# One-hot selection matrices of the last stage: one compare for each chunk from a table with gaps, in place of one compare for four chunks

## The diff under test

A table of the numbers 0 to 124, in 25 runs of five with a gap of one element behind each, is written once at the start of the last stage. The one-hots of a group of four chunks come from four compares of this table with one number per partition, in place of one compare of two broadcast inputs from SBUF; the signal to TensorE is sent after the fourth. The tail's compare reads the same table. Earlier, in the first sparse sum, L1410 makes its one-hots in this form.

```diff
+        gapL = tabT[:, 5160 - R // 5 * IOW:5160].rearrange("p (a b) -> p a b", b=IOW)[:, :, 0:5]
...
-                e.tensor_scalar(B.S2t[b % 2][:, :], iota_f[:, 0:R], tailD[:, b:b + 1], None, ALU.is_equal).then_inc(g_sel, 1)
+                e.tensor_scalar(B.S2t[b % 2][:, :].rearrange("p (a b) -> p a b", b=5), gapL, tailD[:, b:b + 1], None, ALU.is_equal).then_inc(g_sel, 1)
...
-                e.tensor_tensor(B.S2[hot_group(o) % NHG][:, :].rearrange("p (k f) -> p k f", k=HG),
-                                iota_f[:, 0:R].rearrange("p (o f) -> p o f", o=1).broadcast_to([P, HG, R]),
-                                tab3[:, m:m + HG, 1:2].broadcast_to([P, HG, R]), ALU.is_equal).then_inc(g_sel, 1)
+                S = B.S2[hot_group(o) % NHG]
+                for i in range(HG):
+                    h = e.tensor_scalar(S[:, i * R:(i + 1) * R].rearrange("p (a b) -> p a b", b=5), gapL, tab3[:, m + i, 1:2], None, ALU.is_equal)
+                h.then_inc(g_sel, 1)
...
+                own.done(e.tensor_copy(gapL, iota_f[:, 0:R].rearrange("p (a b) -> p a b", b=5)))
+                e.wait_ge(own.s, own.n)
```

## The computation

```python
def _spmm_plus_eye(rows, cols, vals, X):
    msgs = vals[:, None] * X[cols]
    agg = jax.ops.segment_sum(msgs, rows, num_segments=N)
    return agg + X

support = feature @ W1                       # feature: layer norm of x
out = _spmm_plus_eye(rows, cols, vals, support)
out = _batchnorm_relu(out, gamma, beta)
out = _spmm_plus_eye(rows, cols, vals, out @ W2)
x = x + out
# then, with tokens = layer norm of x, over eight experts e (top 2 of the router's softmax):
    h = jax.nn.gelu(tokens @ w1[e] + b1[e], approximate=False)
    y = h @ w2[e] + b2[e]
    out = out + combine[:, e:e + 1] * y
```

## The kernel as it stood

| | |
|---|---|
| time, median of three | 4248.89 us |
| span of the profiled execution | 4626.6 us |
| TensorE matmul (PE), busy | 3828.6 us, 83% of the span |
| weight load (PEld), busy | 3346.5 us, 72% |
| VectorE (DVE), busy | 3301.2 us, 71% |
| ScalarE (ACT), busy | 2957.3 us, 64% |
| GpSimd (POOL), busy | 2841.5 us, 61% |
| gathers of the last stage, L1550 POOL DMA_INDIRECT G<-h,tabT | x1440, 1461.7 us busy, mean 1015 ns |
| chain that ended last, by engine | PE 54%, DVE 16%, issue 12%, ACT 8% |

### Profiler output for the unedited kernel

How to read it: one execution, slowest core, us unless ns; L and a number is a source line. 1 busy time by engine, 2 the same in 40 slices (tenths; PEclk the granted TensorE clock), 3 DMA queues, 4 the chain that set the end, 5 groups by cost and what they waited for, 6 DMA issues and landing times.

```text
span 4626.6 us, 83922 instructions
## 1 busy us (share of the span) xinstructions
PE 3828.6 (83%) x26914; PEld 3346.5 (72%) x26914; DVE 3301.2 (71%) x8596; ACT 2957.3 (64%) x6463; POOL 2841.5 (61%) x2961
## 2 busy tenths in 40 slices
PE   1688888888789998965688888888888888888888
PEld 1688788778677777744577777777777777777778
DVE  8788888888688888855466666666666666666656
ACT  3688888889777777753455555555555555555555
POOL 0477777767566565646666666666666666666551
PEclk9999999999899999976798998988998989999989
DMA  8788888888799898963333333333333333333221
GB/s 237 278 315 309 310 316 308 304 316 293 272 308 305 296 315 292 311 189 116 93 98 101 107 100 98 106 98 99 108 101 102 106 100 108 102 102 106 79 82 30
DMA packets 308791, 857.91 MB, mean 185 GB/s; under 512 B 47937, under 2 KB 133018, under 8 KB 305852
## 3 DMA queue, kind: packets, MB, share of 16 engines
q0 software_dynamic: 140032, 442.58, 29.1%
q1 hardware_dynamic: 166148, 396.53, 26.8%
q10 hardware_dynamic: 2172, 13.35, 0.8%
HBM read 545.71 MB, written 306.56 MB: 184 GB/s over the span
## 4 chain that ended last, share of the span: by engine, by line
PE 54%; DVE 16%; issue 12%; ACT 8%; another core or an unknown queue 4%; DMA 4%; POOL 2%; SPq 0%; ACTq 0%; DVEq 0%; POOLq 0%
PE ps L1765 11%; PE ps L1744 10%; PE ps L1635 4%; PE ps L1464 3%; PE ps L893 2%; DVE S L1410 2%; PE ps L1639 2%; PE ps L1637 2%; PE ps L894 2%; PE ps L862 2%; DMA L<-msgd 2%; PE ps L851 2%; ACT A L959 2%; DVE low L1414 2%
## 5 line engine op out<-in xcount | busy, mean ns | idle before, releaser
L1550 POOL DMA_INDIRECT G<-h,tabT x1440 | 1461.7, 1015 | 828.8 <-issue 383.3
L1843 ACT ACTIVATE ps<-ps,b1T 128x500 f32<-128x500 f32 (+1 forms) x432 | 266.8, 618 | 780.4 <-remote 462.9
L959 ACT ACTIVATE A<-ps,A 128x256 f32<-128x256 f32 x1728 | 689.4, 510 | 83.1 <-PE ps L894 78.7
L1010 POOL DMA_INDIRECT msgd<-A,tabT x432 | 551.5, 1277 | 285.9 <-ACT A L959 169.8
L1616 ACT ACTIVATE gH<-G,tabT 128x256 fp32r<-128x256 f32 x960 | 449.0, 500 | 186.8 <-remote 64.1
L1994 DVE SCALAR_TENSOR_TENSOR X<-ps,X 125x256 f32<-125x256 f32 x800 | 347.0, 477 | 283.2 <-remote 239.5
L893 PE MATMUL ps<-winH,DT 128*128 128x256 f32 x1728 | 474.2, 306 | 51.8 <-issue 18.5
L1596 DVE SCALAR_TENSOR_TENSOR gL<-G,tabT,gH 128x256 fp32r<-128x256 f32 x960 | 442.3, 479 | 80.7 <-ACT gH L1616 52.8
L894 PE MATMUL ps<-winL,DT 128*128 128x256 f32 x1728 | 437.3, 285 | 0.0
L1637 PE MATMUL ps<-gH,s 128*125 128x256 f32 x1067 | 349.8, 329 | 63.1 <-issue 30.6
L893 PEld LDWEIGHTS ps<-winH,DT 128*128 128x128 f32 x1728 | 333.8, 193 | 60.6 <-issue 37.7
(11 more groups left out here) (333 smaller groups left out, 11094.8 us busy)
## 6 DMA issues: line engine op xcount, KB each, us to landing
L<-msgd SPq DMA_DIRECT2D x400, 520.0 KB, 5.6
A<-sbd SPq DMA_DIRECT2D x54, 861.0 KB
msgd<-A SPq DMA_DIRECT2D x100, 325.0 KB
G<-h,tabT POOLq DMA_INDIRECT x1440
winR<-h SPq DMA_DIRECT2D x108, 128.0 KB
A<-in_x SPq DMA_DIRECT2D x10, 1120.0 KB
h<-A ACTq DMA_DIRECT2D x10, 1120.0 KB
acc<-h SPq DMA_DIRECT2D x10, 1120.0 KB
```

The lines of the kernel that those rows point to most:

```text
L959: e.activation(M[:, n, 0:F], psum[4 + v % 4][:, (n % 2) * F:(n % 2 + 1) * F], ACT.Identity, scale=M[:, n, F + 2:F + 3]).then_inc(evc, 1)
L1010: e.indirect_dma_start(msgd, bass.IndirectOffsetOnAxis(ap=idxI[g % 4][:, t:t + 1], axis=0), msg[g % 3][:, t * 4 * RW:(t + 1) * 4 * RW], No ...
L1550: e.indirect_dma_start(B.G[c % GRL], None, of, bass.IndirectOffsetOnAxis(ap=tab3[:, m, 0:1].bitcast(I32), axis=0)).then_inc(gatl[c % GRL], 16)
```

## Measured

The kernel now needs 1.2% less time.

The changed kernel takes 4201.59 us (median of four runs, 4201.09 to 4206.29), the kernel before, run beside it, 4249.96 us. The ratio is 0.9882, with a 95% interval of 0.9869 to 0.9894: 48 us less, and outside the predicted range of 4218 to 4286 us.

A forecast was written before the change was run, and what follows sets the result against it. The prediction took TensorE to bound the last stage, the only one changed. VectorE's added work, +12 us, and the gathers' released hold, -9 us, summed to +3 us: 4252 us, range 4218 to 4286.

The forecast's parts named there:

- so it is ahead: Last stage: GpSimd often waits for TensorE to free a buffer, 197.2 us behind L1635 alone, so gathers rarely pace it.
- only 9 us of the hold: Last stage: gathers should come sooner only at its start and after a late landing, put at 9 us less.
- its own way to the faster side: Last stage: gathers pace TensorE more than waits show, half of 71 us returns, about 4215 us; faster by over 0.2%: 0.31.
- The 6.6% of the chain: From 3000 to 3500 us: the share of the chain of waits that the prediction took for gathers landing late.
- The size of the hold: Last stage, GpSimd: 1362 gathers at 1.012 us against 0.96 us undisturbed, 71 us excess, most of it to go.
- VectorE's added work: Last stage: four compares take 1.08 us, not 0.67 us; 0.41 us more for 400 groups, 164 us.
- the 12 us set down for this work: Last stage: some 7% of VectorE's added 164 us reach the chain through instructions queued behind the compares, about 12 us.

## Afterwards

### Why the prediction was wrong

**The main cause.** The gathers that GpSimd issues pace the last stage, and the old compare, with two inputs in SBUF, held them up. With the old compare for the groups and only the tail's in the new form the kernel took 4243.41 us; the gathers took 1015 ns in the mean, and 173 of them, which began beside the compare, lost 0.29 us each in the mean, 50 us in all. After the change the mean is 984 ns, the single compares cost the gathers nothing, and the time is 4201.59 us. That the gathers pace the stage is seen in both traces: from 2200 to 4000 us GpSimd is never idle for more than 0.3 us, which lie ahead of every gather. A two-input compare added to the changed kernel brought it to 4284.82 us, a longer one-input compare in the same place only to 4230.02 us: some 50 us for the second input (55 by the medians, 51 by the ratios to the kernel before).

**The step that failed: that GpSimd often waits for TensorE to free a buffer, "so it is ahead".** That rested on 197.2 us of waits in the profiled execution of the kernel before, which took 4626.6 us where the timed runs took 4249 us; in it TensorE was busy for 1485 of the 1700 us from 2300 to 4000 us at a mean granted clock of 0.91, and 198 gathers had over 0.6 us of idle time ahead of them, 440 us in all beyond the usual 0.30 us. In a trace of the old compare that took 4239.5 us TensorE was busy for 1585 of these 1700 us at a mean granted clock of 0.97, and only eight gathers had so much, all before 2130 or after 4040 us. There the idle time that ends with the same matmul is 44.0 us, ScalarE waits 363.2 us for gathers to land, and GpSimd is on the chain of waits with 11.8%. Each gather is followed by 0.30 us that the profile doesn't count as busy. 1600 gathers of 1.015 + 0.30 us are 2104 us, and from the first gather to the last it was 2179 us. GpSimd was full, though its busy share from 2300 to 4000 us read 77% (1306.97 of 1700 us). So the prediction gave back only 9 us of the hold, where 50 us of it went and the time fell by 42 us from that kernel's 4243.41 us; its own way to the faster side, half of the hold and 4215 us, was nearest. The 6.6% of the chain that it read as gathers landing late had no name in the profile ("another core or an unknown queue"), and the most idle time that ended so was ScalarE's ahead of the experts' activation L1843 (462.9 us); ahead of the scaling of gathers in L1616 it was 65.2 us.

**The size of the hold: near.** The prediction took 71 us from the mean gather over 0.96 us and ascribed it to the group's compare. 50 us belonged to it; most of the rest is the low part's, which also reads two tensors in SBUF and still holds gathers for 39 us after the change.

**VectorE's added work: right in size, its price open.** Four compares take 1.08 us in place of 0.67 us, as said. VectorE's busy time from 2300 to 4000 us rose from 1283.91 to 1429.35 us, and GpSimd, which paces that stretch, waited for nothing there. Only its waits near the stage's two ends, 92 us with the old compare and 101 us after, could hold a share of the 12 us set down for this work; one trace of each does not show whether they do. A one-input compare of 0.699 us more for each group did cost 28 us, and by the trace through GpSimd again: the stage grew by 34 us and the gathers' holds by 33 us, as the low parts, which read two tensors in SBUF, held gathers for 72 us in place of 39.

**Which VectorE instructions hold a gather.** A gather that began 0.08 us into the two-input compare took 1.42 us, one that began 0.31 us into the one-input compare of 0.699 us took 0.95 us. The Trainium skill's page "SBUF — State Buffer", section "Who interferes with whom", has a VectorE instruction with two SBUF inputs contend with a GpSimd instruction that reads SBUF, and one with at most one SBUF input, outside the two-port modes, not; these two gathers, which read their indices from SBUF, agree.

### What to carry to other kernels

Count an issuing engine's work from start to start of its instructions (here 1.26 us for a gather, of which 0.96 us count as busy), times their number, against the length of the stage; a busy share of 77% was a full engine here. Where a profiled execution is 9% longer than the timed ones, who waits for whom in it can be turned round, so a wait read from it is not proof that an engine is ahead. Beside GpSimd's gathers, one-input VectorE instructions can beat fewer and shorter two-input ones: 0.41 us more of VectorE for each group went with 50 us less of hold and 42 us less of time.

### What the runs showed of the hardware that was not expected

- A gather is held by what runs when it starts: it lost what was left of the two-input compare at that moment, less 0.116 to 0.132 us (152 gathers; 0.59 us left gave 0.46 us more). Of 34 compares that began within 0.12 us after a gather's start, 22 cost it nothing, and 11 of the other 12 stood right behind another two-input instruction.
- A one-input compare can hold gathers too, by its shape. 480 elements in four rows took 0.470 us and held gathers for 15 us in all; 475 elements in five rows took 0.699 us and held none. The Trainium skill's page "VectorE: DVE Perf Modes", section "What auto-detection actually checks", ties the fast two-port mode of a single-input instruction to outermost sizes of source and destination that are both even, or equal. The two durations fit that if the contiguous destination counts as one run of 480 or 475, which no run here shows by itself. On the same condition so do the 125 contiguous elements (296 ns, a small hold) against the same number with gaps (332 ns, none).
- Of the 0.30 us between two gathers GpSimd can use a part: a memset of 0.23 us put there moved the next gather by only 0.08 us.
